# A decoder kernel on one core: the front of the group after next starts earlier, and its softplus series and one recurrence state change their place

## The edit

UNITS moves one state from the tiles to the pairs (7 and 7 beside the two ahead of the pairs). The front's steps stand one pair earlier, and for the fourth group its norm stands at the start of the body. The exponential and the logarithm of the softplus move from the mid into pairs 5 and 6, GpSimd's parts into pairs 6 and 7, and VectorE's series from behind tile 8 into the mid, ahead of the second half of x3_lo. The end of the recurrence stands one tile earlier. ScalarE makes the first decay before the next keys, and VectorE's first products stand ahead of the final addition of the group before. DOWN_LATE is 0, so all down products stay ahead of the next query. One buffer for norm statistics replaces three, and bc_hi has one of its own. The diff is cut: the start of the program (first group's front) and the declarations are left out.

```diff
@@ -26,13 +26,14 @@
 EPS = 1e-5
 
 
-UNITS = [1, 1, 0, 1, 0, 1, 1, 1, 1, 1, 0, 1, 1, 1, 1, 1, 1, 1, 1, 0, 0, 0, 0, 0]
+UNITS = [1, 1, 1, 0, 1, 1, 1, 1, 1, 1, 0, 1, 1, 1, 1, 1, 1, 1, 0, 0, 0, 0, 0, 0]
 PRE, PRE_TOO, PAIR0, LN_SLOT, TILE0 = 0, 1, 2, HP + 2, HP + 3
-TAIL_C, TAIL_LN = 8, 10
-
-FRONT = [["ln"], [], ["conv"], ["silu"], ["split"], ["third_part"], [], []]
-SERIES_AT, DT_AT = 8, 10
-FILL_FRONT = {0: "ln", 5: "conv", 6: "silu", 9: "split", 10: "third_part"}
+TAIL_C, TAIL_LN = 7, 9
+
+FRONT = [[], ["conv"], ["silu"], ["split"], ["third_part"], [], [], []]
+DT_AT = 8
+DOWN_LATE = 0
+FILL_FRONT = {0: "ln", 5: "conv", 6: "silu", 9: "split", 11: "third_part"}
 X3_EARLY = 1
 assert len(UNITS) == TILE0 + MT and sum(UNITS) == NS
...
@@ -333,7 +335,10 @@
         def soft_c(eng, E_, g):
 
             e, c, w = sp_e[:, :, :], sp_c[:, :, :], u[g % 2][:, :, :]
-            eng.wait_ge(*s.at("act_w", (g + 1) * 2))
+            eng.wait_ge(*s.at("act_w", g * 2) if g else s.at("act_e", 1))
+            if g == 0:
+                E_.tensor_scalar(w, e, 1.0, -1.0, ALU.add, ALU.add).then_inc(s["first_w"], 1)
+                eng.wait_ge(*s.at("first_w", 1))
             E_.tensor_tensor(w, e, w, ALU.subtract).then_inc(s["softplus"], 1)
             eng.wait_ge(*s.at("softplus", g * SP_N + 1))
...
@@ -422,6 +427,8 @@
                     if m >= DOWN_LAG:
                         load_w2(g, m - DOWN_LAG)
                 for m in range(MT - DOWN_LAG, MT):
+                    if m == MT - 1 and g + 3 < NG:
+                        load_x(g + 3)
                     load_w2(g, m)
                     if ahead and m in QUERY_AT:
                         load_split(g + 1, QUERY_AT.index(m))
...
@@ -481,8 +488,8 @@
                              x2[:, :, :]).then_inc(s["out_done"], 16)
 
             for g in range(NG):
-                if g + 2 < NG:
-                    load_x(g + 2)
+                if g == 0:
+                    load_x(2)
                 if g + 1 < NG:
                     load_ctx(g + 1)
                 stream(g, g + 1 < NG)
...
@@ -589,31 +596,33 @@
             front_out(1)
 
             def body(g, ahead, further):
+                if further and g:
+                    rstd(0, g + 2)
                 for n in states(PRE, ahead):
                     unit(g + 1, n)
                 for n in states(PRE_TOO, ahead):
                     unit(g + 1, n)
                 for p in range(HP):
                     norm(g, p)
-                    if further and "ln" in FRONT[p]:
+                    if further and g == 0 and p == 0:
                         rstd(0, g + 2)
                     for n in states(PAIR0 + p, ahead):
                         unit(g + 1, n)
+                    if further and p == 6:
+                        front_c(g + 2)
+                if further:
+                    front_u(g + 2)
                 rstd(2, g)
                 for n in states(LN_SLOT, ahead):
                     unit(g + 1, n)
                 if ahead:
                     rope_keys(g + 1)
                 if further:
-                    front_c(g + 2)
+                    front_sum(g + 2)
                 for m in range(MT):
-                    if further and m == 2:
-                        front_u(g + 2)
                     if ahead and m == TAIL_LN:
                         rstd(1, g + 1)
-                    if further and m == SERIES_AT + 2:
-                        front_sum(g + 2)
-                    if further and m == DT_AT + 1:
+                    if further and m == DT_AT + 2:
                         front_out(g + 2)
                     ffn_tile(g, m)
                     for n in states(TILE0 + m, ahead):
...
@@ -677,17 +686,24 @@
                 z = front_ps(g)[2][k][:, :]
                 nc.scalar.activation(dt_[g % 2][:, k, :], z, ACT.Identity,
                                      bias=dt_b[:, k:k + 1]).then_inc(s["act_z"], 1)
-                act.wait_ge(*s.at("bc_split", (g + 1) * SPLIT_N))
                 nc.scalar.activation(sp_e[:, k, :], z, ACT.Abs, bias=dt_b[:, k:k + 1]).then_inc(s["act_abs"], 1)
+
+            def front_exp(g):
+                e, w = sp_e[:, :, :], u[g % 2][:, :, :]
+                act.wait_ge(*s.at("act_abs", (g + 1) * KD))
+                nc.scalar.activation(e, e, ACT.Exp, scale=-1.0).then_inc(s["act_e"], 1)
+                if g:
+                    act.wait_ge(*s.at("act_e", g + 1))
+                    nc.scalar.activation(w, e, ACT.Copy, bias=1.0).then_inc(s["act_w"], 1)
 
             def front_log(g):
                 e, c, w = sp_e[:, :, :], sp_c[:, :, :], u[g % 2][:, :, :]
-                act.wait_ge(*s.at("act_abs", (g + 1) * KD))
-                nc.scalar.activation(e, e, ACT.Exp, scale=-1.0).then_inc(s["act_e"], 1)
+                if g:
+                    act.wait_ge(*s.at("act_w", 2 * g - 1))
+                    nc.scalar.activation(w, w, ACT.Copy, bias=-1.0).then_inc(s["act_w"], 1)
                 act.wait_ge(*s.at("act_e", g + 1))
-                nc.scalar.activation(w, e, ACT.Copy, bias=1.0).then_inc(s["act_w"], 1)
-                act.wait_ge(*s.at("act_w", 2 * g + 1))
-                nc.scalar.activation(w, w, ACT.Copy, bias=-1.0).then_inc(s["act_w"], 1)
+                act.wait_ge(*s.at("bc_split", (g + 1) * SPLIT_N))
+                act.wait_ge(*s.at("pe_z", (g + 1) * KD))
                 nc.scalar.activation(c, e, ACT.Ln, bias=1.0).then_inc(s["act_ln"], 1)
 
             def front_third(g):
...
@@ -870,50 +888,54 @@
             keys(0)
 
             def body(g, ahead, further):
+                if g == 0:
+                    for n in states(PRE, ahead):
+                        decay(g + 1, n)
+                for n in states(PRE_TOO, ahead):
+                    decay(g + 1, n)
                 if ahead:
                     init_y(g + 1)
-                for n in states(PRE, ahead):
-                    decay(g + 1, n)
-                for n in states(PRE_TOO, ahead):
-                    decay(g + 1, n)
                 for p in range(HP):
                     pair_qp(g, p)
-                    if further and p == 2:
+                    if further and p == 1:
                         front_conv_in(g + 2, 0)
+                    if further and p == 3:
+                        front_dt_raw(g + 2)
                     if further and p == 4:
-                        front_dt_raw(g + 2)
-                    if further and p == 5:
                         front_casts(g + 2)
-                    if further and p == 6:
                         front_z(g + 2, 0)
                     if p % 2 == 0 and p:
                         pair_at(g, p - 1)
                     elif p > 2:
                         half_ctx(g, (p - 3) // 2, 1)
-                    if further and p == 3:
+                    if further and p == 2:
                         front_tanh(g + 2)
                     pair_exp(g, p)
                     if p % 2:
                         pair_at(g, p - 1)
-                    if further and p == 2:
+                    if further and p == 1:
                         front_conv_in(g + 2, 1)
+                    if further and p == 3:
+                        front_bc(g + 2)
                     if further and p == 4:
-                        front_bc(g + 2)
-                    if further and p == 6:
                         front_z(g + 2, 1)
                     if p % 2 == 0 and p:
                         half_ctx(g, p // 2 - 1, 0)
                     for n in states(PAIR0 + p, ahead):
                         decay(g + 1, n)
-                    if further and p == 1:
+                    if further and p == 0:
                         normed(0, g + 2, x_raws[g % 2], xn1)
+                    if further and p == 5:
+                        front_exp(g + 2)
+                    if further and p == 6:
+                        front_log(g + 2)
+                    if further and p == 7:
+                        front_third(g + 2)
                 pair_at(g, HP - 1)
                 for j in range(2):
                     half_ctx(g, HP // 2 - 1, j)
                 for n in states(LN_SLOT, ahead):
                     decay(g + 1, n)
-                if further:
-                    front_log(g + 2)
                 for j in range(2):
                     normed(2, g, x2, xn3, j)
                     act.wait_ge(*s.at("pe_x3t", 2 * g + j + 1))
...
@@ -933,10 +955,11 @@
                         ffn_gate(g, m - 1)
                     for n in now:
                         decay(g + 1, n)
-                    if further and m == 1:
-                        front_third(g + 2)
-                    if ahead and m == TAIL_LN:
+                    if ahead and m == TAIL_LN + 1:
                         normed(1, g + 1, x1, xn2)
+                if further:
+                    for n in states(PRE, True):
+                        decay(g + 2, n)
                 if ahead:
                     tail_hq(g + 1)
```

(42 more changed lines are left out.)

## What the kernel has to compute

```python
T_ALL, SEQ = 2048, 64          # 32 sequences of 64 tokens, 256 channels
x = x + ssm(layernorm(x))      # conv of 4 taps, silu, 16 states per channel
x = x + xattn(layernorm(x), ctx)
x = x + ffn(layernorm(x))

def ssm(x):
    xc = silu(conv(x) + conv_b)
    dt_raw, B, C = split(xc @ x_proj_w.T)
    dt = softplus(dt_raw @ dt_proj_w.T + dt_proj_b)
    # per state: h[t] = exp(dt*A) * h[t-1] + dt*B*xc ; y = sum over states of C*h + D*xc
def xattn(x, ctx):
    # 16 heads: query, rope, latent scores against ctx, softmax, context, output projection
def ffn(x):
    # 8 experts of 176 and a shared one; the 2 best by sigmoid score are mixed
    # silu(x @ w1) * (x @ w3) @ w2, run densely for all experts
```

## Baseline

| what | value |
|---|---|
| time, median of 3 (lowest to highest) | 1099.39 us (1094.22 to 1099.61) |
| the profiled execution: time, span | 1101.97 us, 1100.0 us |
| mean granted TensorE clock | 0.899 of full speed |
| busy, whole span | TensorE 79%, VectorE 72%, ScalarE 39%, GpSimd 33% |
| chain that ended last | TensorE 46%, VectorE 34%, ScalarE 6%, issue 4%, DMA 2% |
| 600 to 700 us, mostly tiles of the second group | TensorE 68.0, VectorE 79.4, GpSimd 52.5 us busy |
| 700 to 800 us, mostly pairs of the third group | TensorE 95.3, VectorE 82.2 us busy |
| scans of two tiles with a state, in the chain | start at 621.74 and 628.97 us |
| up products of two tiles of the last group, in the chain | start at 1055.36 and 1060.06 us |

### Profiler output for the unedited kernel

One profiled execution on the slowest core, in us unless ns is written; L12 is line 12 of the kernel. 1 busy time (PEld: TensorE's weight loads), 2 busy tenths in 40 slices (PEclk: granted clock), 3 DMA queues, 4 the chain that ended last, 5 costly groups with the idle time before them and its releaser, 6 DMA issues.

```text
span 1100.0 us, 11919 instructions
## 1 busy us (share of the span) xinstructions
PE 864.5 (79%) x4144; PEld 600.1 (55%) x4144; DVE 793.1 (72%) x1014; ACT 424.8 (39%) x1131; POOL 361.0 (33%) x209
## 2 busy tenths in 40 slices
PE   1356867799985759799985658799975789999798
PEld 0143345565673547465673446465763566667676
DVE  3499898788859994788859994759859953342422
ACT  2465573365543212255543212244423321333221
POOL 3023343012345573022344573012325750111122
PEclk9768865899988898899988898899988999999899
DMA  9025941111102223321102222222012223220152
GB/s 286 0 115 190 326 191 29 48 69 48 39 4 87 72 72 103 88 78 49 39 1 92 72 72 91 86 72 63 25 28 74 86 86 120 82 68 21 49 162 62
DMA packets 43996, 91.99 MB, mean 84 GB/s; under 512 B 8033, under 2 KB 19553, under 8 KB 43329
## 3 DMA queue, kind: packets, MB, share of 16 engines
q1 hardware_dynamic: 43936, 91.23, 25.5%
HBM read 76.02 MB, written 15.20 MB: 83 GB/s over the span
## 4 chain that ended last, share of the span: by engine, by line
PE 46%; DVE 34%; ACT 6%; issue 4%; DMA 2%; POOL 1%; SPq 0%; DVEq 0%; ACTq 0%; POOLq 0%
PE bank L1298 16%; PE bank L1428 10%; DVE h L1067 9%; PE bank L1554 4%; DVE v L1056 4%; DVE da L1061 3%; DVE v L1063 3%; PE bank L1477 3%; PE bank L1441 2%; PE bank L1466 2%; DVE h L1047 2%; DVE region L1150 2%; DVE region L1151 2%; PE bank L1533 1%; DVE region L1123 1%
## 5 line engine op out<-in xcount | busy, mean ns | idle before, releaser
L1298 PE MATMUL bank<-x_hi,w_hl 128*128 128x512 f32 x752 | 275.9, 427 | 44.4 <-DVE region L1150 44.4
L1298 PEld LDWEIGHTS bank<-x_hi,w_hl 128*128 128x128 f32 x752 | 149.0, 198 | 88.8 <-issue 57.6
L547 POOL TENSOR_TENSOR y<-y,h 128x1024 f32<-128x1024 f32 x62 | 153.6, 2477 | 64.1 <-DVE h L1067 63.6
L560 POOL TENSOR_TENSOR region<-region 128x512 f32<-128x512 f32 x52 | 97.6, 1878 | 189.3 <-ACT region L634 182.4
L1067 DVE TENSOR_TENSOR_SCAN h<-da,v 128x1024 f32<-128x1024 f32 x64 | 152.7, 2386 | 2.2
L1298 PE MATMUL bank<-x_lo,w_hl 128*128 128x512 f32 x376 | 153.0, 407 | 0.0
L554 POOL TENSOR_TENSOR region<-region,sm_s 128x512 f32<-128x512 f32 x32 | 36.1, 1128 | 347.6 <-DVE sm_s L1141 347.6
L634 ACT ACTIVATE region<-bank 128x512 f32<-128x512 f32 x116 | 69.3, 597 | 206.3 <-PE bank L1428 129.0
L1428 PE MATMUL bank<-region,n_mat 128*64 128x512 f32 x512 | 122.8, 623 | 17.4 <-DVE region L1123 16.1
L1123 DVE TENSOR_TENSOR region<-bank,rope_q 128x1024 f32<-128x1024 f32 x96 | 114.8, 1219 | 26.2 <-PE bank L1298 22.5
L1554 PE MATMUL bank<-w,region 128*128 128x256 f32 x416 | 99.6, 386 | 2.6 <-DMA w<-in_w 2.6
(11 more groups left out here) (176 smaller groups left out, 1290.6 us busy)
## 6 DMA issues: line engine op xcount, KB each, us to landing
w_hl<-w_split SPq DMA_DIRECT2D x52, 512.0 KB, 3.9
w_hl<-w_split SPq DMA_DIRECT2D x32, 768.0 KB, 4.3
w<-in_w SPq DMA_DIRECT2D x52, 128.0 KB, 2.1
w_split<-w_hl SPq DMA_DIRECT2D x8, 768.0 KB, 3.3
x<-in_w SPq DMA_DIRECT2D x13, 256.0 KB, 9.9
x_raw<-in_x SPq DMA_DIRECT2D x4, 512.0 KB, 4.7
region<-in_wq SPq DMA_DIRECT2D x1, 2048.0 KB, 10.8
w_split<-x_hi SPq DMA_DIRECT2D x4, 512.0 KB, 4.9
```

Of the source, the lines that this page charges most:

```text
L547: nc.gpsimd.tensor_tensor(y[:, :, :], y[:, :, :], h[:, n % SLOTS], ALU.add).then_inc(s["y_add"], 1)
L560: nc.gpsimd.tensor_tensor(act_h[:, m, :], th_f[:, m % 2, :], gw[:, m % 2, :], ALU.mult).then_inc(s["pool_act"], 1)
L1298: last = mm(b, l, r, start=i_ == 0, stop=i_ == len(pairs) - 1)
```

## Timing with the edit

The edit saved 1.2% of the run time.

The kernel after takes 1083.82 us (median; 1082.59 to 1086.07), the kernel before 1098.11 us in the same comparison. The ratio is 0.9878, with a 95% interval from 0.9845 to 0.991. The profiled execution has a span of 1084.0 us against 1100.0 us.

A forecast was written before the change was run, and what follows sets the result against it. VectorE paces tiles with states, TensorE those without; both nearly fill the pairs, and a serial chain links feed-forward to next query. Gains of 31.5 less 12.5 us give 19, slightly reduced: 1082 us, 8 times in 10 between 1070 and 1096.

The forecast's parts named there:

- the series: FFN tiles: moving VectorE's softplus series out ends TensorE's 8.21 us wait for two token groups, 16 us at most.
- its overrun in the mid: Mid: the moved softplus series outlasts VectorE's 4.93 us wait there, costing 3 us, twice, 6 us.
- The tiles: FFN tiles: gain of 16 us at most from the softplus series leaving, and 7.5 us from one state fewer.
- one state: FFN tiles: one state fewer saves about 2.5 us in three groups, 7.5 us.
- The pairs: Head pairs: the extra state costs 4.5 us over three groups; exponential, logarithm and table loads on ScalarE cost 2 us.
- the added state: Head pairs: filling the gap costs 0.3 us, with the front's convolution beside it perhaps 1.5, three times, 4.5 us.
- The mid: Between head pairs and feed-forward: the softplus series moves into VectorE's 4.93 us wait and costs 3 us, twice, 6 us.
- The seam: Between feed-forward and next pairs: earlier decay and products first give 3.3 us in two seams, 1.3 in the third, 8 together.
- the final addition's 1.28 us: Seam: this addition stands ahead of VectorE's products; putting the products first was counted in the 8 us gain.
- VectorE's wait of 2.04 us for the decay: Seam: ScalarE makes the decay late; making it earlier was counted in the 8 us gain.

## Looking back

### Why the time came out near the forecast, though its terms did not

**The main cause.** The kernel became 14.3 us faster (1098.11 to 1083.82 us) mostly because the softplus series no longer stands between the feed-forward tiles on VectorE, where it made TensorE wait 8.21 us in each of two token groups. With the series, and the sum that GpSimd makes from it, put back into the tiles the kernel took 1096.67 us, only 2.9 us under the 1099.52 us of the kernel before measured beside it; the tiles grew by 8.3 and 7.8 us, and the wait returned with 8.20 us. The earlier start of the first group is the second cause: with it alone, on top of the kernel before, the time fell by 5.2 us, to 1094.32 us. Against both stand losses in the head pairs (18.7 us) and in the mid (9.0 us). A good part of them comes from GpSimd's part of the softplus, which now runs there: with these operations cut to one column the kernel took 1071.42 us, 12.4 us less than the kernel after. That is what these operations still cost and not what their move added, since before the change one of them stood in a tile that took 5.1 us longer for it in each of two groups.

**The step that held: the series.** The prediction priced its removal from the tiles at 8.21 us for each of two groups, 16 us, and its overrun in the mid at 3 us for each. With the series put back the tiles grew by 16.1 us, and the mids fell by 2.9 and 3.2 us. Reading TensorE's wait behind the block gave the gain. The cost came out right partly by luck: the idle time of 4.93 us alone would have left an overrun of 5.9 us at the old length of 10.8 us, and the 3 us were a guess that the series would run shorter with less GpSimd traffic. It did, in 6.84 us, and overran by 1.9 us. About 1.0 us of each mid's difference is TensorE's second set of routing products, which took 2.5 and 2.7 us in the kernel after and 1.5 and 1.6 us with the series put back; both lengths occur in the kernel before too.

**The tiles gained more than forecast, 33 us instead of 24.** The forecast took the series (16) and one state (7.5). The state gave less: with it put back the tiles of three groups grew by 1.5, 1.7 and 2.3 us, 5.5 us in all. Missed was that one of the tiles with a state took 12.3 us instead of 7.23 in the first two groups before, where a GpSimd operation of the softplus ran in it and VectorE's two floors and scan took 2.65, 1.77 and 4.31 us instead of 0.68, 0.68 and 2.29; in the kernel after no such tile is left, and the third group, which has no softplus to run, had none before either. That is 5.1 us twice. It is no pure gain: GpSimd's operations on the softplus now lengthen the pairs.

**The pairs lost 18.7 us, where the forecast had 4.5 for the added state and 2 for ScalarE.** This is the step that failed most. The state itself, forecast at 1.5 us for a group, was sized well where it stands without other new work: in the third group the pairs grew by 0.8 us, and in the second by 1.4 us outside pair 6 (5.6 less 4.2). Two things were not seen. First, the place of the state against other pieces of VectorE: in the first group it shares pair 0 with the front's norm, and the pair took 17.52 us, against 9.72 with the norm alone. With the old list of states and the front's new places, a state met the convolution instead and that pair took 18.95 us; the kernel then took 1102.96 us. Second, the forecast put the cost of the moved softplus on ScalarE, with 2 us that came from no row, but it came from GpSimd: pair 6 grew from 11.15 to 15.32 us, a floor from 0.68 to 2.84 and a scan from 2.29 to 4.32 us, and all of that went away when GpSimd's operations were cut short with ScalarE's work unchanged. The Trainium skill, "SBUF — State Buffer", section "SBUF: two separate sides", says that a pair of ports is an exclusive lock between GpSimd and those VectorE operations that run in a 2-port perf mode or have two inputs in SBUF (these only against a GpSimd operation that reads SBUF): the one that starts first has the pair for its whole instruction, and the other is blocked. This case's trace agrees: in the kernel after, every floor on v that takes more than 2 us starts about 0.5 us after the start of a GpSimd operation and ends 0.55 to 0.56 us after its end, as if it had begun only then.

**The mid lost 9.0 us instead of 6.** Besides the series' overrun, a third GpSimd operation of the softplus ran beside the last state ahead of the norm, and its floor took 2.85 us instead of 0.68. With GpSimd's operations on the softplus cut to one column, the mids of the first two groups fell by 1.1 and 1.3 us.

**The seam gained 2.3 us instead of 8.** The forecast counted the final addition's 1.28 us as saved once the products stood ahead of it. But the product on TensorE that follows waits for that addition too (5.49 us in the trace, released by it). A step was taken off one consumer and left on the next. In the last of the three seams, which has no states, the addition had run before while VectorE waited for the query; behind the products TensorE waits 2.51 us for it, and this seam grew by 0.8 us. The other part of the forecast held: VectorE's wait of 2.04 us for the decay is gone. In the first seam, though, which gained only 0.4 us, TensorE waited 2.02 us for the last down weights instead of 0.21; their load now stands behind a load of tokens. In all four profiled kernels with this order of loads the wait was 1.54 to 2.64 us, and 0.70 us at most in their later seams, which have no such load. That the order is the cause is not shown: the kernel before waited 1.96 us in its last seam without one, and no run changed the order alone. The front's norm, moved into the same seam, waited 4.35 us for these tokens, at a place where VectorE had waited 7.57 us for TensorE before.

**The start was not in the sum at all, and gave 8.7 us in the trace.** The forecast took the changes ahead of the first query for no more than rearrangements. VectorE had a wait of 4.41 us there for ScalarE's cast, which one more state ahead of it now covers, and the first softplus ended earlier. The 8.7 us are one trace against one: the kernels with this start reached the first softmax maximum between 203.53 and 205.97 us, so the gain lies between 7.0 and 9.5 us against the one trace of before.

So 1082 us was met at 1083.82 by terms that made up for each other: 9 us too little for the start and 9 for the tiles, against 12 too little for the pairs, 6 too much for the seam and 3 too little for the mid. That the total came within 2 us is luck.

**What stays open.** The runs do not add up exactly: the third group's tiles, untouched by the series, also came out 3.0 us longer in the run with the series put back, at a lower granted clock (0.90 against 0.94), so the share of the series in the 14.3 us is known to a few us only: the medians give 12.9 us, the stages of the two traces 10.0 (16.1 less 6.1), and the two ratios to the kernel before, 0.9964 and 0.9878, about 9.4. The state beside the norm in pair 0 and the order of the two loads were read from traces and not tried alone. Whether GpSimd's softplus could stand where VectorE is idle was not tried.

### What to carry to other kernels

Price a block that moves by the wait that ends behind it at the old place (here the gain came within 0.5 us of it in each group) and by how far the block's length at the new place, which its new neighbours set (6.84 us here instead of 10.8), exceeds the idle time there. Then ask of the new place which pieces of the same engine share its slot, and what the other engine of a shared port runs at that moment: in the second group's pairs VectorE next to GpSimd cost 4.2 us and the moved state 1.4. A reordering ahead of one consumer gains little until the next consumer stops waiting for the same result.

### What the hardware showed

GpSimd operations of 2.7 to 2.8 us on 128x1024 elements held back VectorE's floor (2.84 us instead of 0.68) and scan (4.32 us instead of 2.29) that began about 0.5 us behind them, for almost their whole remaining length, and did not merely slow them. The order decides: a scan that began at 859.42 us in the kernel after kept its 2.29 us, and the GpSimd operation that began 0.2 us behind it took 3.15 us instead of 1.28. The norm's operations on 128x4 elements showed the same: 0.16 us became 2.29 us beside an addition of GpSimd. VectorE operations that read one operand from a bank beside such operations kept their 1.2 us (1.17 to 1.22).
